# Foreign rows transposed by VectorE from a second host layout, instead of by TensorE

**Profile.** One profiled execution on the slowest core, in us unless ns is written; L12 is line 12 of the kernel. 1 busy time (PEld: TensorE's weight loads), 2 busy tenths in 40 slices (PEclk: granted clock), 3 DMA queues, 4 the chain that ended last, 5 costly groups with the idle time before them and its releaser, 6 DMA issues.

```text
span 1214.0 us, 18925 instructions; the slowest of 8 cores (1210.8 to 1214.0 us)
## 1 busy us (share of the span) xinstructions
PE 1181.1 (97%) x6304; PEld 569.6 (47%) x6304; DVE 479.3 (39%) x730; ACT 341.1 (28%) x498; POOL 95.2 (8%) x172
## 2 busy tenths in 40 slices
PE   4899999999999999999999999999999999999997
PEld 2444444444444444444444444444454454444443
DVE  5553434344432222222223334443444444444445
ACT  3422222222222211221223332333332332333331
POOL 2221211111110001111000000000000000000000
PEclk9899999999999999999999999999999999999999
DMA  9779999549433852956545764232034035365541
GB/s 285 212 210 196 168 224 234 128 104 256 105 75 79 136 99 79 270 155 165 142 136 114 97 159 135 62 97 61 9 79 139 10 87 139 63 167 143 159 122 70
DMA packets 64461, 163.01 MB, mean 134 GB/s; under 512 B 7280, under 2 KB 7280, under 8 KB 62832
## 3 DMA queue, kind: packets, MB, share of 16 engines
q1 hardware_dynamic: 58752, 138.73, 41.9%
q0 software_dynamic: 5616, 23.07, 12.5%
HBM read 134.51 MB, written 50.33 MB: 152 GB/s over the span
## 4 chain that ended last, share of the span: by engine, by line
PE 91%; DMA 6%; ACT 1%; SPq 1%; DVE 1%; issue 1%; DVEq 0%; ACTq 0%
PE ps L1053 19%; PE ps L1026 19%; PE ps L977 14%; PE ps L930 11%; PE ps L937 11%; PE ps L1077 5%; PE ps L963 5%; DMA xn_s<-xnr 4%; PE pst L1037 3%; PE ps L948 2%; PE pst L912 2%; DMA wgi<-wgu 2%; SPq L365 1%; PE pst L1065 1%; ACT xnq L816 0%
## 5 line engine op out<-in xcount | busy, mean ns | idle before, releaser
L1053 PE MATMUL ps<-xbuf,pT 128*128 128x512 bf16 x1088 | 246.6, 379 | 1.3 <-DVE oacc L746 1.3
L1026 PE MATMUL ps<-kbuf,qt 128*128 128x512 bf16 x1088 | 246.4, 379 | 0.0
L930 PE MATMUL ps<-xnq,wgu_b 128*128 128x512 bf16 x768 | 184.8, 384 | 6.1 <-ACT wgu_b L796 3.2
L937 PE MATMUL ps<-xnq,wgu_b 128*128 128x512 bf16 x768 | 183.3, 382 | 0.0
L977 PE MATMUL ps<-wd_b,hact 128*128 128x512 bf16 x768 | 168.2, 379 | 1.2 <-DVE hact L681 1.2
L1026 PEld LDWEIGHTS ps<-kbuf,qt 128*128 128x128 bf16 x1088 | 106.0, 98 | 126.4
L879 ACT ACTIVATE pT<-pst 128x1024 bf16<-128x1024 bf16 (+1 forms) x72 | 70.4, 978 | 326.1 <-PE pst L1037 326.1
L1053 PEld LDWEIGHTS ps<-xbuf,pT 128*128 128x128 bf16 x1088 | 103.4, 98 | 112.8 <-issue 1.4
L681 DVE TENSOR_TENSOR hact<-silu,ps 128x512 bf16<-128x512 bf16 x96 | 65.6, 687 | 202.2 <-PE ps L937 200.7
L704 DVE TENSOR_REDUCE mx<-ps 128x1 f32<-128x1024 f32 (+1 forms) x72 | 83.9, 1166 | 110.8 <-PE ps L1026 109.2
L937 PEld LDWEIGHTS ps<-xnq,wgu_b 128*128 128x128 bf16 x768 | 75.7, 99 | 92.6 <-issue 3.5
(11 more groups left out here) (50 smaller groups left out, 670.9 us busy)
## 6 DMA issues: line engine op xcount, KB each, us to landing
xst<-xo SPq DMA_DIRECT2D x48, 512.0 KB, 6.4
kbuf<-kT_s SPq DMA_DIRECT2D x64, 256.0 KB, 5.7
xbuf<-xn_s SPq DMA_DIRECT2D x64, 256.0 KB, 5.6
xn_s<-xnr SPq DMA_DIRECT2D x48, 256.0 KB, 6.6
kT_s<-kst SPq DMA_DIRECT2D x48, 256.0 KB, 5.8
wgu_b<-wgu POOLq DMA_DIRECT2D x20, 512.0 KB, 12.4
xst<-xq SPq DMA_DIRECT2D x16, 512.0 KB, 15.1
xres<-xq SPq DMA_DIRECT2D x16, 512.0 KB, 6.0
```

The costliest lines, as they stand in the source:

```text
L930: ins = t.matmul(ps[:, lo:lo + 512], wgu[:, hb % WG, 0, c, :], xnq[:, 4 * qb:4 * qb + 4, c, :], start=(c == 0), stop=(c == DC - 1))
L937: ins = t.matmul(ps[:, lo + 512:lo + 1024], wgu[:, hb % WG, 1, c, :], xnq[:, 4 * qb:4 * qb + 4, c, :], start=(c == 0), stop=(c == DC - 1))
L1026: ins = t.matmul(sc[:, 512 * i:512 * (i + 1)], qt[grp][:, tile % 4, c, :], kbuf[slot][:, :, c, :], start=(c == 0), stop=(c == DC - 1))
L1053: ins = t.matmul(ps[:, 2048 + hf * 512:2048 + (hf + 1) * 512], pT[:, n % 2, 4 * i + jj, :], xbuf[slot][:, jj, hf * 512:(hf + 1) * 512], st ...
```

**Starting point.**

| what | us |
|---|---|
| time, median of 3 runs | 1215.51 (1214.85 to 1219.64) |
| the profiled execution, its own time | 1215.52 |
| its span on the slowest core (cores 1210.8 to 1214.0) | 1214.0 |
| TensorE busy | 1181.1 (97%) |
| VectorE busy | 479.3 (39%) |
| ScalarE busy | 341.1 (28%) |
| DMA moved, hardware queue and software queue | 138.73 MB, 23.07 MB |
| ScalarE, emptying the transposes of foreign tiles (kst) | 48.6, 48 times |

**Computes.**

```python
xn = layernorm(x)                                  # x: (2, 8192, 1024) f32, no scale, no bias
q, k, v = xn @ Wq, xn @ Wk, xn @ Wv                # 1024 x 1024
s = softmax(causal(q @ k.T) / 32) @ v
g = silu(ffn(xn))       # down(silu(xn @ Wg.T) * (xn @ Wu.T)), hidden 3072, int32 weights / 127
return x + s * g
```

**Modification.** The host hands over the foreign rows a second time (xop): the 32 x 32 squares of each tile are put at the places that they have in the transposed tile, not yet turned inside. For each foreign tile SyncE loads this second form (load_columns) as well as the rows; ScalarE copies mean and reciprocal deviation of the tile's rows to the partitions where the squares need them (spread_statistics, for two tiles at once); VectorE normalizes the second form in four quarters and turns its squares with one transpose into kst (transposed_copy). TensorE and ScalarE no longer transpose and empty foreign tiles. To make room, rows of tiles 16 to 43 have four slots instead of eight, those from 44 on two instead of three, and xnr2 and kst2 one instead of two.

```diff
                 order.append(("no", w[1] + 2))
+            order.append(("tm", w[1]))
         else:
+            if w[1] + 1 < NX:
+                order.append(("no", w[1] + 1))
+            order.append(("tm", w[1]))
             if w[1] + 2 < NX:
                 order.append(("st", w[1] + 2))
-            if w[1] + 1 < NX:
-                order.append(("no", w[1] + 1))
     return order
...
     xst = at("xst", [128, 8, DM], F32, WD)
+    xsp = at("xsp", [128, 4, DC, 4, 32], F32, WD + 16384)
     xnr = at("xnr", [128, 4, DM], BF16, WD + 32768)
     kst = at("kst", [128, 4, DC, 128], BF16, WD + 40960)
     xno = at("xno", [128, 16, DM], BF16, HACT + 32768)
     wgi = [at("wgi%d" % k, [128, 2, DC * 128], I32, off)
            for k, off in enumerate((HACT + 16384, HACT + 24576, HACT + 81920, HACT + 90112))]
     wgu = at("wgu_b", [128, WG, 2, DC, 128], BF16, R)
-    xst2 = at("xst2", [128, 3, DM], F32, R)
-    xnr2 = at("xnr2", [128, 2, DM], BF16, R + 12288)
-    kst2 = at("kst2", [128, 2, DC, 128], BF16, R + 16384)
+    xst2 = at("xst2", [128, 2, DM], F32, R)
+    xsp2 = at("xsp2", [128, 2, DC, 4, 32], F32, R + 8192)
+    xnr2 = at("xnr2", [128, DM], BF16, R + 16384)
+    kst2 = at("kst2", [128, DC, 128], BF16, R + 18432)
     silu = at("silu", [128, 4, 512], BF16, R + 20480)
     gst = at("gst", [128, 2, DM], BF16, R + 20480)
     ident = at("ident_b", [128, 128], BF16, R + 24576)
     mv = at("mv", [128, NX, 2], F32, R + 24832)
     veps = at("veps", [128, NX], F32, R + 25344)
-    rstd = at("rstd", [128, NX], F32, R + 25600)
     bn6 = at("bn6", [128, 4, 12], F32, R + 25856)
...
                 if x < X1:
-                    if x >= 8:
+                    if x >= 20:
+                        s.wait_ge(s_norm, x - 3)
+                    elif x >= 8:
                         s.wait_ge(s_norm, x - 7)
-                    s.dma_start(out=xst[:, x % 8, :], in_=src).then_inc(s_xl[x % 8], 16)
+                    s.dma_start(out=xst[:, row_slot(x), :], in_=src).then_inc(s_xl[row_slot(x)], 16)
                 else:
                     k = x - X1
-                    if k >= 3:
-                        s.wait_ge(s_norm, x - 2)
-                    s.dma_start(out=xst2[:, k % 3, :], in_=src).then_inc(s_xl2[k % 3], 16)
+                    if k >= 2:
+                        s.wait_ge(s_norm, x - 1)
+                    s.dma_start(out=xst2[:, k % 2, :], in_=src).then_inc(s_xl2[k % 2], 16)
+            def load_columns(x):
+                if x < X1:
+                    if x >= 20:
+                        s.wait_ge(s_tm, x - 19)
+                    else:
+                        s.wait_ge(s_norm, x - 3)
+                    s.dma_start(out=xsp[:, x % 4, :, :, :].rearrange("p c a i -> p (c a i)"),
+                                in_=xop_h[x - 16]).then_inc(s_xpl[x % 4], 16)
+                else:
+                    k = x - X1
+                    if k >= 2:
+                        s.wait_ge(s_tm, x - 17)
+                    s.dma_start(out=xsp2[:, k % 2, :, :, :].rearrange("p c a i -> p (c a i)"),
+                                in_=xop_h[x - 16]).then_inc(s_xpl2[k % 2], 16)
...
                     x = w[1]
-                    if x < X1:
-                        if x + 8 < X1:
-                            load_rows(x + 8)
-                    elif x + 3 < NX:
-                        load_rows(x + 3)
+                    if x < 12:
+                        load_rows(x + 8)
+                    if 13 <= x < 16:
+                        load_columns(x + 3)
+                    if 15 <= x < X1 - 5:
+                        load_rows(x + 5)
+                    if X1 <= x < NX - 2:
+                        load_rows(x + 2)
                     if x == 15:
...
                             store_transposed(x - 1)
+                        if x + 3 < X1:
+                            load_columns(x + 3)
+                        if X1 < x < NX - 1:
+                            load_columns(x + 1)
                         if x - 16 < 16:
...
                     s.wait_ge(s_su, LAST_F + 1)
-                    for k in range(3):
+                    for k in range(2):
                         load_rows(X1 + k)
+                        load_columns(X1 + k)
                 if w[0] == "q" and w[1] == 15:
...
                 if x < X1:
-                    src = xst[:, x % 8, :]
+                    src = xst[:, row_slot(x), :]
                     dst = xno[:, x, :] if x < 16 else xnr[:, x % 4, :]
                     if x >= 20:
                         v.wait_ge(s_xs[x % 4], 16 * ((x - 16) // 4))
-                        v.wait_ge(s_tt, x - 3)
                 else:
                     k = x - X1
-                    src, dst = xst2[:, k % 3, :], xnr2[:, k % 2, :]
-                    if k >= 2:
-                        v.wait_ge(s_xs2[k % 2], 16 * (k // 2))
-                        v.wait_ge(s_tt, x - 1)
+                    src, dst = xst2[:, k % 2, :], xnr2[:]
+                    if k >= 1:
+                        v.wait_ge(s_xs2, 16 * k)
                 v.tensor_scalar(out=dst, in0=src, scalar1=mv[:, x, 0:1],
-                                scalar2=rstd[:, x:x + 1], op0=ALU.subtract,
+                                scalar2=mv[:, x, 1:2], op0=ALU.subtract,
                                 op1=ALU.mult).then_inc(s_norm, 1)
+            def transposed_copy(x):
+                k = x - X1
+                if x < X1:
+                    v.wait_ge(s_xpl[x % 4], 16 * ((x - 16) // 4 + 1))
+                    src, dst = xsp[:, x % 4, :, :, :], kst[:, x % 4, :, :]
+                else:
+                    v.wait_ge(s_xpl2[k % 2], 16 * (k // 2 + 1))
+                    src, dst = xsp2[:, k % 2, :, :, :], kst2[:]
+                v.wait_ge(s_mq, 16 * ((x - 16) // 2 + 1))
+                if x >= 17:
+                    v.wait_ge(s_tm, x - 16)
+                for rows in range(4):
+                    stat = mq[:, rows, (x // 2) % 2, x % 2, :]
+                    v.tensor_scalar(out=xpn[:, :, rows, :], in0=src[:, :, rows, :],
+                                    scalar1=stat[:, 0:1], scalar2=stat[:, 1:2],
+                                    op0=ALU.subtract, op1=ALU.mult).then_inc(s_nx, 1)
+                v.wait_ge(s_nx, 4 * (x - 15))
+                if x < X1:
+                    if x >= 20:
+                        v.wait_ge(s_ks[x % 4], 16 * ((x - 16) // 4))
+                elif k >= 1:
+                    v.wait_ge(s_ks2, 16 * k)
+                v.transpose(out=dst.rearrange("p c q -> p (c q)"),
+                            in_=xpn[:].rearrange("p c a i -> p (c a i)")).then_inc(s_tm, 1)
...
+            def spread_statistics(x):
+                a.wait_ge(s_pw, x + 2)
+                if x >= 20:
+                    a.wait_ge(s_tm, x - 18)
+                for k in range(4):
+                    for rows in range(4):
+                        a.activation(out=mq[32 * k:32 * k + 32, rows, (x // 2) % 2, :, :],
+                                     in_=mv[32 * rows:32 * rows + 32, x:x + 2, :],
+                                     func=AF.Copy).then_inc(s_mq, 1)
             for w in ORDER:
                 if w[0] == "x":
                     x = w[1]
+                    if 15 < x < X1 and x % 2 == 1 and x + 1 < X1:
+                        spread_statistics(x + 1)
+                    if x >= X1 and x % 2 == 0:
+                        spread_statistics(x)
+                    if x >= 16:
+                        continue
                     if x == 3:
                         cast(0, 0)
                     a.wait_ge(s_tt, x + 1)
-                    if x < 16:
-                        dst = xnq[:, x, :, :]
-                    elif x < X1:
-                        dst = kst[:, x % 4, :, :]
-                        if x >= 20:
-                            a.wait_ge(s_ks[x % 4], 16 * ((x - 16) // 4))
-                    else:
-                        k = x - X1
-                        dst = kst2[:, k % 2, :, :]
-                        if k >= 2:
-                            a.wait_ge(s_ks2[k % 2], 16 * (k // 2))
-                    a.activation(out=dst.rearrange("p c q -> p (c q)"),
+                    a.activation(out=xnq[:, x, :, :].rearrange("p c q -> p (c q)"),
                                  in_=tr[:, (x % 2) * 1024:(x % 2 + 1) * 1024],
...
                 if w[0] == "x":
-                    transpose_tile(w[1])
+                    if w[1] < 16:
+                        transpose_tile(w[1])
                 elif w[0] == "f":
...
             [rows[s, :, peers[jj]] for s in range(NT) for jj in (1, 2, 3)]))
+        xop = np.ascontiguousarray(
+            xo.reshape(48, 4, 32, DC, 4, 32).transpose(0, 4, 2, 3, 1, 5)).reshape(48, 128, DM)
         i = np.arange(128)
         mask = np.concatenate([
             np.where((i[None, :] < i[:, None]) | ((i[None, :] == i[:, None]) & (p <= j)), 0.0, NEG)
             for p in peers], axis=1).astype(np.float32)
         in_maps.append({
```

(60 more changed lines are left out.)

**Effect.** Change in run time: +1.2%.

The changed kernel is slower: ratio to the kernel before 1.012 (95% interval 1.010 to 1.015), three executions at 1231.1 to 1234.1 us against a median of 1216.6 us in six executions of the kernel before beside them. The profiled execution took 1234.14 us, its span is 1232.5 us on core 1, the core that was shown before too.

The account below looks back on a forecast made before the run. The prediction took TensorE to set the end where the change acts, with the DMA as the cost. Its terms: 1215.5 - 28.5 + 15 + 5 = 1207 us, range 1187 to 1233 us.

Parts of the forecast that it names:

- The saving, 28.5 us: Foreign tiles: removing 384 TensorE transposes, with no idle time before them, saves 28.5 us of TensorE's own order of work.
- The gate and up steps, 15 us: 75 to 265 us: about 21 more loads ask 42 us against 27 us of idle DMA; 15 us given back.
- The down-projection, 5 us: Down-projection: xnr and kst become single buffers, each tile looping through a 6.6 us store; 5 us given back.
- The strongest way to slower: Late rows and columns make VectorE hold hact back, 30 us; down-projection loses 10 us: 1227 us; slower by over 0.5%: 0.31.

**Why the prediction was wrong.**

The forecast was 1207 us: 28.5 us of TensorE's transposes saved, 15 us given back to the DMA in the gate and up steps, 5 us in the down-projection. The changed kernel is 1.2% slower, about 1231 us. The main cause: VectorE takes the foreign tiles and TensorE's own next inputs in one order, and the change gave it more to wait for in that order. TensorE stopped twice for it: up to 17 us in the gate and up steps, where it waited for VectorE's product hact and VectorE for rows in SyncE's full queue (28.1 us between 75 and 200 us, none before), and up to 19 us at the start of the attention, behind the last two foreign tiles. With nothing moved but the order of the second place (statistics ahead of the transposed copies, and the copies of the last two tiles behind the first units of the attention) the kernel came to 1.000 of the time before (0.998 to 1.001). On the core that the profile shows, 21 us were saved, 19 lost in the first place and 20 in the second, which is the 18.5 us by which its span grew.

- *The saving, 28.5 us: mis-sized.* It was TensorE's busy time, and the busy times of its pipelined matmuls overlap. The timeline before shows eight transposes starting at 99.86 us and the next matmul at 100.31 us: 0.45 us per tile, 21 us for 48 tiles. The two undisturbed stages bear it out, 8.5 and 8.9 us for 20 tiles each. The Trainium skill ("VectorE: DVE Perf Modes", "The three transpose paths") gives 390 ns for a 128x128 bf16 transpose on TensorE and 311 ns on VectorE. Here TensorE's eight took 0.45 us of its order, 56 ns each, and VectorE's one instruction for eight such squares 1.245 us, 156 ns each, with the squares already at their places: in this batch the order of the two is the other way round.
- *The gate and up steps, 15 us: right in kind, a little small.* This stage came out 15.7 us longer although eight tiles' transposes, 3.6 us, were gone: 19 us lost, of which some 4 us are matmuls at a granted clock of 0.53 and 0.54 behind the stops. The cause that was named, added bytes on full DMA engines, is shown for most of it. The kernel before with four row slots stopped 2.2 to 4.1 us for hact and took 1.005 of the time; with the added loads on top, read by nobody, and no added work on VectorE, it stopped 6.1 to 14.7 us and took 1.013. By the median core of one execution each, the slots delay the end of this stage by 4 us and the loads by another 11. The working had set the loads against idle DMA behind 170 us, but the stops came between 140 and 180 us, where the DMA was full before the change too (share 1.04 up to 170 us). A longer lead for the rows alone, taken one tile later, did not help (stops of 11.8 to 19.0 us with it and 10.6 to 17.8 without, 1.009 of the time in either case); it moved VectorE's waits to the stores and to the second form. What VectorE's added work does there (four quarter normalizations and a transpose, 2.6 us per tile, estimated at 2.1) was not separated: the changed kernel ends the stage another 2 us later though 3.6 us of transposes are gone, so some 5 us are left for it and for whatever else differs. Loading only an eighth of the second form of tiles 20 to 43 left 7.9 to 13.0 us, with four full loads and the small ones' places in the queue remaining.
- *The down-projection, 5 us: the step that failed.* The loop through a single buffer and a store of 6.6 us was seen, and 5 us were put down for it without a working; what stands between the last down step and the attention was not priced. The down steps hid the loop: they ended 1.7 us earlier than before. The cost came behind them, 20.3 us more than before between the first score matmul and the first weights-times-values matmul, 18 us of it a gap and the rest score matmuls at a granted clock of 0.59. VectorE stood 24 us at the stage's beginning, for a store that SyncE issued behind a burst of key, query and value loads (it stood 23.8 us there before the change as well, for rows); a tile then took 7.8 us, TensorE's steps give 8.3 us per tile, and so the delay was hardly made up. The kernel before made it up at 3.0 to 5.7 us a tile. And tiles 62 and 63 follow the last down step in ScalarE's order: its sixteen copies, VectorE's two copies and one store stood ahead of the first maximum. With only the statistics moved ahead, the gap ahead of the first transposed weights (0.8 us before, 12.2 to 18.8 us after the change) stayed at 10.8 us or more; with the two copies moved as well it was 1.9 us on all cores.
- *The strongest way to slower*, VectorE holding hact back for 30 us and 10 us lost in the down-projection, 1227 us, named the first place with the right mechanism, for rows; for the second form VectorE did not wait in the changed kernel. That its sum came near 1231 us is luck: the two losses were 19 and 20 us, and the saving 21. It was given too little chance, 0.31 for slower by over 0.5%, since the second place was priced by a loop and not by who has to be done before the attention can start.

**What to carry to other kernels.**

Price what an engine saves by the distance between the starts of its neighbours on the timeline, not by busy time. When work moves to an engine that works in program order, ask at each of its waits what else stands behind it; and look at the end of each stage, where the last pieces have nothing left to hide under, and put what is read late behind what is needed next. A load more in a full queue delays what stands behind it there, also transfers that had been in time.

**What was not expected of the hardware.**

Between 75 and 200 us the slowest core's DMA engines moved 26.8 to 27.2 MB in the kernel before, in the changed one, and with four slots with and without added loads, about 215 GB/s; over all cores of these four it was 26.1 to 28.8 MB, 209 to 230 GB/s, so the added loads hardly raised what passed. An eighth of a load's bytes still landed after 25.6 us. Four normalizations of a quarter (128x256 f32 to bf16) took VectorE 1.38 us, one of the whole 0.81 us.
